# One VectorE operation moved ahead of two others, and one attention matmul moved behind the t1 product, in a two-stage cross-attention kernel

**Profiler page.** The page is one execution under the profiler, slowest core; times in us unless marked ns, Lnnn a source line. Parts: engine busy times, 40 slices in busy tenths (PEclk is TensorE's granted clock), DMA queues, the critical chain, the costliest instruction groups (busy, mean ns, idle before and its releaser), DMA issues.

```text
span 322.7 us, 5402 instructions
## 1 busy us (share of the span) xinstructions
PE 310.4 (96%) x1823; PEld 240.1 (74%) x1823; DVE 238.4 (74%) x453; ACT 170.0 (53%) x403; POOL 124.2 (38%) x70
## 2 busy tenths in 40 slices
PE   7989789899999999999999999999999999999995
PEld 3768668677778788787878778787777878787674
DVE  6576848568787777878777787878778787857782
ACT  4723439265755545575554557555455745546650
POOL 2652200805427090542709063270906327060320
PEclk9999999999999999999999999999999999999999
DMA  7603244363625525344453634455253625138023
GB/s 275 246 26 123 74 101 139 74 173 115 175 87 125 186 72 174 114 121 145 134 177 74 173 108 119 151 128 182 76 169 119 178 78 143 36 85 179 33 67 130
DMA packets 32880, 41.00 MB, mean 127 GB/s; under 512 B 7406, under 2 KB 15854, under 8 KB 32860
## 3 DMA queue, kind: packets, MB, share of 16 engines
q1 hardware_dynamic: 32716, 40.73, 43.0%
q10 hardware_dynamic: 144, 0.01, 0.0%
HBM read 28.22 MB, written 12.51 MB: 126 GB/s over the span
## 4 chain that ended last, share of the span: by engine, by line
PE 85%; DVE 7%; ACT 3%; issue 2%; DMA 2%; POOL 1%; SPq 0%; DVEq 0%; POOLq 0%
PE ring_ps L917 36%; PE pv_ps L1097 27%; PE ring_ps L925 4%; PE s_ps L1049 4%; PE ring_ps L1002 4%; PE s_ps L1038 3%; PE ring_ps L1010 2%; DMA pgv_raw<-w_pgv_dram 2%; PE pv_ps L917 1%; DVE x L738 1%; DVE shift L674 1%; POOL x_l L379 1%; ACT probs L470 1%; PE s_ps L917 1%; PE ring_ps L1081 1%
## 5 line engine op out<-in xcount | busy, mean ns | idle before, releaser
L384 POOL TENSOR_TENSOR out_sb<-scaled,x 128x512 f32<-128x512 f32 x30 | 48.0, 1602 | 173.0 <-DVE scaled L749 173.0
L470 ACT ACTIVATE probs<-s_ps,shift 128x512 f32<-128x512 f32 x60 | 41.1, 689 | 42.6 <-DVE shift L674 42.6
L465 ACT CAST v_h<-ring_ps 128x256 fp32r<-128x256 f32 x60 | 22.4, 373 | 70.1 <-PE ring_ps L917 70.1
L761 DVE TENSOR_TENSOR pt_l<-pt,pt_h 128x512 fp32r<-128x512 f32 x56 | 46.6, 833 | 13.2 <-ACT pt_h L484 13.2
L1097 PE MATMUL pv_ps<-pt_l,v_h 128*128 128x512 f32 x128 | 54.7, 427 | 0.6
L1097 PE MATMUL pv_ps<-pt_h,v_h 128*128 128x512 f32 x128 | 53.5, 418 | 0.5 <-ACT pt_h L488 0.3
L1097 PE MATMUL pv_ps<-pt_h,v_l 128*128 128x512 f32 x128 | 50.6, 396 | 0.0
L697 DVE TENSOR_TENSOR phig<-ring_ps,pack_a 128x256 f32<-128x256 f32 x60 | 25.3, 422 | 25.1 <-ACT v_h L465 23.8
L379 POOL TENSOR_TENSOR x_l<-x_sb,x_h 128x1024 fp32r<-128x1024 f32 x16 | 38.9, 2432 | 12.1 <-DVE x_h L615 9.4
L917 PE MATMUL ring_ps<-pgv_wh,ctx_h 128*128 128x512 f32 x120 | 38.2, 399 | 1.4 <-DVE theta_l L726 0.8
L674 DVE TENSOR_REDUCE shift<-s_ps 128x1 fp32r<-128x512 f32 x60 | 37.3, 680 | 1.3 <-PE s_ps L1038 1.3
(11 more groups left out here) (156 smaller groups left out, 493.9 us busy)
## 6 DMA issues: line engine op xcount, KB each, us to landing
ctx_sb<-ctx_dram SPq DMA_DIRECT2D x16, 512.0 KB, 5.2
x_sb<-x_dram SPq DMA_DIRECT2D x16, 512.0 KB, 3.4
out_dram<-out_sb SPq DMA_DIRECT2D x32, 256.0 KB, 2.1
kq_st<-kq_dram SPq DMA_DIRECT2D x45, 128.0 KB, 2.9
kq_dram<-kq_parts SPq DMA_DIRECT2D x60, 64.0 KB, 2.1
inv_all<-inv_dram SPq DMA_DIRECT2D x15, 256.0 KB, 4.2
pgv_raw<-w_pgv_dram SPq DMA_DIRECT2D x1, 512.0 KB, 4.9
klast_all<-klast_dram SPq DMA_DIRECT2D x4, 128.0 KB, 3.9
```

Source lines behind the costliest of these rows:

```text
L384: nc.gpsimd.tensor_tensor(out_sb[b.of2()][:, c, :], scaled[:, c, :], x1[b.of4()][:, c, :], ALU.add).then_inc(out_saved, 1)
L470: nc.scalar.activation(probs[:, j, :], s_ps[j][:], ACT.Exp, bias=shift[:, j:j + 1].bitcast(F32), accum_out=rowsum[:, j:j + 1]).then_inc(ex ...
L761: nc.vector.tensor_tensor(pt_l[:, i, :], pt[:, i, :], pt_h[:, i, :].bitcast(F32), ALU.subtract).then_inc(ptl_saved, 1)
```

**Starting point.**

| What | Number |
|---|---|
| time, median of 3 runs (lowest to highest) | 324.46 us (324.2 to 324.69) |
| profiled execution: time, span | 324.54 us, 322.7 us |
| PE busy | 310.4 us, 96% of the span |
| VectorE (DVE) busy | 238.4 us, 74% |
| ScalarE (ACT) busy | 170.0 us, 53% |
| chain that ended last | PE 85%, DVE 7%, ACT 3%, issue 2%, DMA 2% |
| DVE x (L738), 28 operations | mean 749 ns; 9.2 us idle ahead of them in all, 9.1 of it waiting for PE |
| DVE pt_l (L761), 56 operations | mean 833 ns; 13.2 us idle ahead of them, waiting for ACT pt_h |
| loads of weights for pt_l steps (L1097) | 11.7 us idle ahead of them, 6.6 of it waiting for DVE pt_l |
| granted TensorE clock | 9 (90% or more) in all 40 slices |

**Task.**

```python
# stage 0, per sample (theta from x; phi and g from the context x_2)
theta_x = conv1x1(theta_w, theta_b, x).T
phi_x = conv1x1(phi_w, phi_b, x_2)
g_x = conv1x1(g_w, g_b, x_2).T
y = ((theta_x @ phi_x / 512) @ g_x).T
x1 = batchnorm(conv1x1(w_w, w_b, y)) + x
# stage 1, per sample (q from x1; k and v from the context)
q = (Wq @ x1 + bq[:, None]).T
k = Wk @ ctx + bk[:, None]
v = Wv @ ctx + bv[:, None]
attn = softmax(q @ k, axis=-1)
out = v @ attn.T + x1
```

**Patch.** In every slot from 3 on but the last, VectorE computes the fourth quarter of pt_l before the two halves of x1 instead of after them. In every slot from 3 on, TensorE does attention steps 0 to 3 (instead of 0 to 4) ahead of pgv0 (in the last slot, ahead of t1), and steps 4 to 8 (instead of 5 to 8) behind t1. The operations and their operands are the same.

```diff
@@ VectorE, slot(s) @@
                         save_pt_low(c, 2)
                         save_pgv(s.plus(1), 0)
                         save_t1_low(s)
+                        save_pt_low(c, 3)
                         for h in range(CK):
                             save_x1(s, h)
-                        save_pt_low(c, 3)
                         row_max(b, range(NT))
                         scale_out(c, 0)
                         split_x_high(s.plus(1))
@@ TensorE, slot(s) @@
                     product_mt(s)
-                    attend(c, 0, range(0, 5))
+                    attend(c, 0, range(0, 4))
                     if is_static(s, LAST):
                         product_t1(s)
-                        attend(c, 0, range(5, 9))
+                        attend(c, 0, range(4, 9))
                         scores(b)
...
                     else:
                         project_pgv(s.plus(1), 0)
                         product_t1(s)
-                        attend(c, 0, range(5, 9))
+                        attend(c, 0, range(4, 9))
                         product_wy(s, 0)
                         product_wy(s, 1)
                         scores(b)
                         attend(c, 0, range(9, 12))
```

**Predicted.** TensorE was taken to bound the kernel, with 85% of the chain. Terms: 0.17 + 0.31 = 0.48 us in each of 12 slots, 5.8 us, taken as 5.6; forecast 318.9 us, range 317.8 to 321.2.

**After the run.** Change in run time: -1.5%.

| Kernel | Time, median (lowest to highest) | Ratio to the kernel before |
|---|---|---|
| before | 324.46 us (324.0 to 324.69) | |
| after | 319.66 us (319.61 to 319.92) | 0.9845, 95% interval 0.9822 to 0.9868 |

Each median here is of five runs. The change made the kernel 4.8 us faster; 5.6 us were forecast. The profiled execution took 319.62 us. From the page of the kernel after: its span, the engines of the chain that ended last, and the load of weights for the pt_l steps (the number before the arrow is idle time ahead of the loads, then its main releaser).

What follows compares the result with a forecast made beforehand.

Steps and rivals of the forecast that it cites:

- the wait of attention step 11 for the fourth low half of the probabilities (pt_l): From step 10 over step 11 to pgv1: two distances take 0.77 us instead of 0.46; removing the wait saves 0.31 us a slot.
- The wait of wy0 for v_l of pgv0: From step 8 over wy0 to its second matmul: 0.63 us instead of 0.46; removing the wait saves 0.17 us a slot.
- a wait of pgv0 for theta_l: At pgv0, starting 0.23 us earlier: some gain may return as a small wait, so 5.6 us was taken instead of 5.8.
- The strongest way to the other side: On VectorE, pt_l delays x1, row maxima, keys and queries beyond slack: 0.3 us a slot, 328 us; chance of slower 0.03.

**Why the prediction was right, and which term was mis-sized.**

TensorE's records leave hardly any gap (busy 96% of the span); a wait shows as a longer distance between the starts of two matmuls, which are 0.23 us apart otherwise. A slot is one turn of the loop over the samples; t1 is a product in it, and the mean slot is the mean distance of the starts of t1.

- **Main cause: the wait of attention step 11 for the fourth low half of the probabilities (pt_l).** Step 11 is the last attention matmul of the first half of the channels, and reads that low half, which VectorE computed behind both halves of x1. The prediction put the wait at 0.31 us in each of 12 slots. With this operation moved alone ahead of x1, the time fell from 324.78 to 322.07 us, and the two distances over step 11 from 0.77 to 0.47 us; the mean slot went from 18.79 to 18.54 us. This is two thirds of what a slot lost in all (0.25 of 0.37 us), and the mechanism was as forecast: the operation went into time that VectorE had spent waiting for wy0 (of its 9.1 us of waiting for PE ahead of x1 none is left after the change).
- **The wait of wy0 for v_l of pgv0** (wy0, the first product that gives x1, overwrites the PSUM bank of pgv0, the first projection block of the next sample, so it waits until VectorE has saved v_l from there) was put at 0.17 us, and it went too: the two distances over wy0 fell from 0.63 to 0.47 us. With the attention step moved alone, the time fell from 324.78 to 323.32 us and the mean slot by 0.11 us, since the step's new place also costs something at pgv0. Both parts together shortened the slot by 0.37 us, about the sum of 0.25 and 0.11.
- **The term that was mis-sized is what comes back at pgv0.** The prediction took 5.6 us instead of 5.8, so 0.2 us in all, for a wait of pgv0 for theta_l, which VectorE reads from the PSUM bank that pgv0 overwrites. In the trace it is 0.77 us instead of 0.70 over three matmul distances, 0.07 to 0.08 us a slot, 0.9 us over 12 slots. theta_l follows the theta product through ScalarE's theta_h, and its distance to that product does not shrink when pgv0 moves forward: with a second attention step moved, the extra time at pgv0 was 0.31 us and the slot 18.64 us instead of 18.42. So of none, one and two steps one is the best, and it already reaches the limit.
- **A smaller part is not explained.** From pgv2, the first projection block left to the next slot, to the theta product, 12 projection matmuls and four of scores, it took 3.67 us before (172.67 to 176.34) and 3.71 us after (170.11 to 173.82). No matmul waits there, and the granted clock is 1.00 in both; the matmuls start a little further apart all along. The kernels in which the fourth low half was moved have it, that with the attention step alone has not (171.69 to 175.37, 3.68 us). Why is open. Over 12 slots it is 0.5 us.
- **The strongest way to the other side did not come.** The prediction feared that the fourth low half, waiting at the head of VectorE's queue, would hold back x1 and the row maxima. It waits 0.50 us for its high half, but the row maxima start 4.11 us after t1 instead of 4.37 (164.20 against 160.09 us, and 166.81 against 162.44 us before). Still, that the start of the row maxima counts was right in kind: with the low half between the halves of x1, they started at 4.42 us, step 11 did not wait either, and the kernel gained 3.6 us (321.23 against 324.78 us) instead of 4.8 to 5.0. About 1 us of this difference is the longer slot (18.51 against 18.42 us, 11 times), and the rest lies outside the slots compared. In the slot the loss is at pgv0 (0.85 instead of 0.77 us over three matmul distances), by way of GpSimd, whose last operation held up VectorE's first low half and theta_l behind it.

The two waits that the prediction found were the cause, and the time was 0.8 us above the forecast. The 12 changed slots gave 4.6 us (227.82 to 223.24 us) where 5.6 were forecast; most of what is missing came back at pgv0. The profiled run after also began slot 3 0.19 us earlier, ahead of anything that the change touches, so a part of how close the total came is luck.

**What to carry to other kernels.**

On an engine that is busy 96% of the span, look for places where two neighbouring matmuls start further apart than usual, and ask what the second one reads that ended last; moving that one operation ahead of two that wait anyway gave 2.7 us here. When work is shifted from before a step to behind it, check the producer of the step that now comes earlier: a margin of 0.15 us was not enough. Judge an order on VectorE also by what it does to GpSimd's timing, because the two can hold each other up far from the place that was changed.

**What the runs showed of the hardware.**

- **A wait that is over a little before a matmul's turn still costs time.** theta_l ended 0.15 us ahead of pgv0's turn (158.48 against 158.40 + 0.23) and the stream still lost 0.07 us; v_l of pgv0 ended just on wy0's turn before the change (163.79), and cost 0.17 us. The load of weights stands waiting too: it started 0.11 us behind the end of theta_l (158.59) and 0.06 us behind that of v_l (163.85), and takes 0.19 us, where without a wait it runs during the matmul ahead (160.82 for 161.05). Where v_l ended a whole matmul (0.24 us) ahead of wy0's turn, after the change, the load started at 161.50, 0.06 us behind it again, and nothing was lost.
- **VectorE and GpSimd hold each other up.** In all eight profiled runs, in each of the slots looked at (4 to 14), the first low half of the probabilities ended 0.54 to 0.56 us after GpSimd's ctx_l (the low half of the context), whenever that was, and took 1.1 to 1.7 us instead of 0.68; VectorE's cast of the context to its high half ended as long after GpSimd's operation on x (0.8 to 1.4 us for an operation that takes 0.68 on x). In one kernel (the low half between the halves of x1, and VectorE's first scaling of the output earlier) the cast of x ended 0.55 us after a GpSimd addition and took 1.40 us instead of 0.68. It goes the other way too: that addition took 1.29 us there (168.56), ahead of the cast, and 1.68 us in the kernel after, where it started while the cast of x ran (167.35; the cast from 167.19 to 167.87). Not every VectorE operation is held: v_l, which reads one operand from PSUM and one from SBUF, took 0.41 us in the middle of ctx_l (155.44 in the kernel after) as elsewhere. The Trainium skill, SBUF — State Buffer, section "SBUF: two separate sides", says that VectorE and GpSimd share a pair of ports as an exclusive lock, which a VectorE operation with two SBUF inputs (against a GpSimd operation that reads SBUF), or in a two-port mode, and a GpSimd operation take for a whole instruction. These traces agree: the low half of the probabilities reads two SBUF tensors, as GpSimd's ctx_l does, and these operations do nearly all of their work after GpSimd's has ended (0.55 of 0.68 us). No run here shows in which mode the casts ran.
